# Patch embedding: the weights loaded six consecutive rows to a partition, and the patches turned in steps of six

### What is the reference?

```python
def _L0_tok_ref(images, W, b):
    PATCH = 16
    B, H, Wd, C = images.shape
    p = PATCH
    hp, wp = (H // p, Wd // p)
    x = images.reshape(B, hp, p, wp, p, C)
    x = x.transpose(0, 1, 3, 2, 4, 5)
    x = x.reshape(B, hp * wp, p * p * C)
    return jnp.einsum('bnd,de->bne', x, W) + b
...
h = _L0_tok_ref(x, L0_tok_W, L0_tok_b)
h = jnp.concatenate([jnp.broadcast_to(cls_tok, (h.shape[0], 1, h.shape[2])), h], axis=1)
h = h + _L0_attn_ref(_layernorm(h, axis=-1), ...)
h = h + _L0_ffn_ref(_layernorm(h, axis=-1), ...)
```

### Which lines change?

The weight's 768 rows are laid out so that partition p holds rows 6p to 6p+5 (before: rows p, p+128, ..., p+640), so one partition's share is one run of 4,608 bytes in DRAM instead of six runs of 768 bytes. To match, block k of a turned group takes the patch elements k, k+6, k+12, ... (24 bytes apart in the row) instead of 128 neighbouring ones.

```diff
                 for k in range(KC):
                     mm = pe.transpose(ps[:, 2 * (j % 2) + k // 4, (k % 4) * 128:(k % 4 + 1) * 128],
-                                      x_c[:, j, k * 128:(k + 1) * 128], ident[:, :])
+                                      x_c[:, j, :].rearrange("p (q k) -> p q k", k=KC)[:, :, k], ident[:, :])
                 mm.then_inc(xt_psum, 1)
...
-            act.dma_start(tokw_sb, tok_w.rearrange("(c p) d -> p c d", p=128)).then_inc(tokw_in, 16)
+            act.dma_start(tokw_sb, tok_w.rearrange("(p c) d -> p c d", p=128)).then_inc(tokw_in, 16)
```

### Where does the old version spend its time?

The page is one execution under the profiler, slowest core; times in us unless marked ns, Lnnn a source line. Parts: engine busy times, 40 slices in busy tenths (PEclk is TensorE's granted clock), DMA queues, the critical chain, the costliest instruction groups (busy, mean ns, idle before and its releaser), DMA issues.

```text
span 230.1 us, 4409 instructions
## 1 busy us (share of the span) xinstructions
PE 177.0 (77%) x1552; PEld 138.4 (60%) x1552; DVE 170.0 (74%) x439; ACT 134.9 (59%) x194; POOL 46.7 (20%) x71
## 2 busy tenths in 40 slices
PE   2799999897999631777936030999699999999960
PEld 2699985657999531766933030973456556566640
DVE  3587668997998899999588897835557766676640
ACT  0727853758799999994118312035756776777510
POOL 7503921600000000000000003375011112221111
PEclk9999999999555555598555555599999999999997
DMA  6979990002992000000019920022600000000000
GB/s 230 322 236 326 265 221 10 0 0 72 338 326 89 1 0 0 3 0 3 0 50 283 435 128 1 15 74 64 174 9 17 17 20 16 3 17 23 34 6 3
DMA packets 16790, 22.04 MB, mean 96 GB/s; under 512 B 1951, under 2 KB 15968, under 8 KB 16384
## 3 DMA queue, kind: packets, MB, share of 16 engines
q1 hardware_dynamic: 13616, 19.31, 27.2%
q0 software_dynamic: 992, 1.69, 2.2%
q10 hardware_dynamic: 2160, 0.75, 1.4%
HBM read 18.86 MB, written 3.24 MB: 96 GB/s over the span
## 4 chain that ended last, share of the span: by engine, by line
PE 51%; DVE 23%; ACT 13%; DMA 5%; issue 4%; POOL 2%; ACTq 1%; DVEq 0%; POOLq 0%
PE ps L805 10%; PE ps L543 7%; PE ps L783 7%; PE ps L650 5%; DMA area_d<-in_L_tok_W_dram 5%; PE ps L793 5%; ACT area_d L1464 4%; PE ps L778 4%; DVE small L936 3%; DVE small L935 3%; PE ps L636 3%; PE ps L685 3%; DVE small L930 2%; DVE small L931 2%; PE ps L532 2%
## 5 line engine op out<-in xcount | busy, mean ns | idle before, releaser
L1277 DVE TENSOR_TENSOR area_a<-ps,area_d 64x384 f32<-64x384 f32 x48 | 26.7, 556 | 10.3 <-PE ps L785 9.2
L805 PE MATMUL ps<-w_sb,area_a 128*64 x144 | 25.5, 327 | 2.0 <-issue 1.1
L807 PE MATMUL ps<-area_c,area_a 128*64 128x192 f32 x144 | 25.5, 327 | 0.0
L805 PEld LDWEIGHTS ps<-w_sb,area_a 128*64 128x64 f32 x144 | 19.6, 137 | 8.2 <-issue 6.1
L496 POOL DMA_INDIRECT out_dram<-area_a x12 | 11.7, 972 | 56.1 <-DVE area_a L1292 56.1
L668 PE MATMUL ps<-identb,area_a 96*102 96x96 bf16 x128 | 11.1, 257 | 12.9 <-ACT area_d L1464 10.7
L1555 ACT ACTIVATE area_a<-ps 128x768 f32<-128x768 f32 x12 | 9.7, 810 | 17.8 <-PE ps L793 17.8
L807 PEld LDWEIGHTS ps<-area_c,area_a 128*64 128x64 f32 x144 | 19.6, 137 | 0.0
L668 PEld LDWEIGHTS ps<-identb,area_a 96*102 96x102 bf16 x128 | 9.7, 170 | 14.4 <-ACT area_d L1464 11.5
L593 PE MATMUL ps<-w_sb,w_t 96*96 96x512 bf16 (+1 forms) x108 | 17.7, 313 | 0.6 <-POOL w_sb L465 0.6
L783 PE MATMUL ps<-w_sb,area_a 128*64 x48 | 18.1, 499 | 0.0
(11 more groups left out here) (246 smaller groups left out, 443.9 us busy)
## 6 DMA issues: line engine op xcount, KB each, us to landing
w_sb<-in_L_ffn_W_dram SPq DMA_DIRECT2D x6, 768.0 KB, 9.4
area_a<-in_x_dram SPq DMA_DIRECT2D x2, 1536.0 KB, 10.2
w_sb<-in_L_ffn_W_dram SPq DMA_DIRECT2D x2, 1536.0 KB, 12.9
area_d<-in_L_ffn_b_dram SPq DMA_DIRECT2D x1, 3072.0 KB, 14.7
w_rest<-in_L_ffn_W_dram SPq DMA_DIRECT2D x2, 768.0 KB, 15.3
slots<-area_c SPq DMA_DIRECT2D x1, 1176.0 KB, 7.5
area_a<-slots SPq DMA_DIRECT2D x1, 784.0 KB, 4.6
area_c<-in_L_ffn_b_dram SPq DMA_DIRECT2D x1, 768.0 KB, 8.2
```

Of the source, the lines that this page charges most:

```text
L805: pe.matmul(ps[unit(0), Y_BANK, 0:C], h_t[k][:, f, unit(0)], w2_sb[:, even, f, :], start=f == 0, stop=f == FC - 1)
L807: mm = pe.matmul(ps[unit(1), Y_BANK, 0:C], h_t[k][:, f, unit(1)], w2_odd[k][:, f, :], start=f == 0, stop=f == FC - 1)
L1277: v.tensor_tensor(g_sb[k][unit(u), a * FH:(a + 1) * FH], ps[unit(u), 2 * k + a, 0:FH], b1_rows[unit(u), e[u], a * FH:(a + 1) * FH], ALU.ad ...
```

### How long did it take before?

| | before |
|---|---|
| time, median of 3 runs | 233.53 us (232.55 to 234.03) |
| the profiled execution: time, span | 231.83 us, 230.1 us |
| granted TensorE clock, mean over the span | 0.816 |
| busy: PE matmul, PE weight load | 177.0 us (77%), 138.4 us (60%) |
| busy: VectorE, ScalarE, GpSimd | 170.0 us, 134.9 us, 46.7 us |
| queue of the images (q1): packets, MB | 13616, 19.31 |
| queue of the embedding weight (q10): packets, MB | 2160, 0.75 |

### What happened to the run time?

Run time went up by 1.1%.

The change made the kernel slower: 233.39 us (median of 22 runs, 231.17 to 236.17) against 231.51 us for the kernel before, timed beside it (22 runs, 228.24 to 234.17). The ratio is 1.0114, with a 95% interval of 1.008 to 1.0148; it leaves disturbed runs out on both sides, while the medians of all runs differ by 0.8%. The profiled executions say less than the medians, since single runs of either kernel spread over 5 to 6 us: the one after took 231.66 us (span 229.5), the one before 231.83 us (span 230.1).

The account below looks back on a forecast made before the run. The prediction took the chain from the embedding weight's load through TensorE's products and turns as the bound. From 233.5 us, -0.5 for the load and 0 for the turns gave 233.0 us, between 231.8 and 238.0 us.

Parts of the forecast that it names:

- the term of -0.5 us for the load: Start of the embedding stage: an earlier weight landing gains about half of TensorE's 0.99 us idle time, -0.5 us.
- The allowance: First images and first pack: the weight, sharing DMA engines, may delay them, so only about half of 0.99 us is gained.
- The turns, priced at 0: The embedding stage's 48 turns on TensorE, read 24 bytes apart: weight loads overlap turns, likeliest cost 0.
- The rival that the prediction named: Embedding turns: strided load twice as long, six turns 1.3 us, adding 5.2 us, 238.2 us; this or milder, chance about 0.3.
- the weight's landing did set the first product: Start of the embedding stage: the weight load takes 10.52 us and its landing sets the stage's start, first product at 11.45.
- What the stage lost reached the next one: After the embedding stage: later work follows TensorE, so the -0.5 us was expected to reach the kernel's end.

### Why was the prediction wrong?

The prediction said 233.0 us from 233.53, a gain of 0.5 us. The kernel became slower: 233.39 us against 231.51 us of the kernel before, timed anew beside it, 1.9 us between the medians and a ratio of 1.0114. That 233.39 lies near 233.0 is luck: the 233.53 us that the forecast started from was the median of three runs, and 22 runs of the same kernel gave 231.51.

**The step that failed is the term of -0.5 us for the load.** It took the 0.99 us that TensorE idled for the weight as the gain at most and expected half of it, allowing that the weight could delay the images. The allowance was too small: the whole gain was lost. The weight did land 2.1 us sooner (8.4 us after its issue instead of 10.5), but it was needed no sooner than 10.46 us, and the first images landed at 9.02 us, so that the first pack moved from 7.67 to 9.04 us. The first product therefore came at 11.62 us instead of 11.45. In the four profiles with the new load it came at 11.40 to 11.67 us, in the four with the old load into the unpadded tile at 11.03 to 11.48, so where 0.5 us was expected there was no gain. The new load is the main cause of the measured slowdown: with it alone, and the turns as before, the kernel took 233.31 us against 231.46 us, a ratio of 1.0141 (1.0079 to 1.0202).

**How the load delays the images** can be counted in the trace's DMA records, packets and KB that started in each microsecond, on the images' queue (q1) and the weight's (q10):

```
            3-4 us       4-5 us       5-6 us       9-10 us      10-11 us
before q1   26, 319 KB   32, 393 KB   32, 393 KB   200, 144 KB  122, 211 KB
       q10   6,   5 KB   27,  21 KB   32,  25 KB   195, 144 KB  123,  87 KB
after  q1   20, 246 KB   21, 258 KB   27, 332 KB   218, 167 KB  288, 258 KB
       q10  19,  88 KB   26, 120 KB   23, 106 KB   217,  35 KB  289,  43 KB
```

While both queues have work they take turns packet by packet, about one for one. A packet here is one run of the load: in the records between 4 and 6 us before, an image packet starts within 5 ns of the end of 98% of the weight's packets. An image packet is 12,288 bytes and took 460 ns in the median. A weight packet of 768 bytes took 36 ns beside it and costs the images little; one of 4,608 bytes took 178 ns, and the images fall from 393 to 258 KB in the same microsecond. If 16 DMA engines serve one packet of each in turn, these times give an estimate of 16 x 1000 / (460 + 36) = 32 image packets in a microsecond before and 25 after, near the 32 and the 20 to 27 that were counted. The larger load also starts earlier, with its first packet at 2.34 us instead of 3.62; how much of the images' delay comes from this head start and how much from the longer packets, no run separates.

Between 9 and 11 us the attention weights, in packets of 768 bytes, used to alternate with the embedding weight's and now alternate mostly with the tiny bias loads left on q10, in packets of 4 and 32 bytes, so that q10 moves 78 KB where it moved 230 and the two queues together 504 KB where it was 585. The second images and the attention weights land 1.5 to 1.9 us later as well. The Trainium skill, "DMA: Bandwidth & Descriptors", section "Queues, rings and completion order", says that each DMA engine serves the queues in rotation at the granularity of packets. By that rule larger packets take a larger share, and the trace agrees, with 32 packets against 32 between 5 and 6 us before. In the same place the Trainium skill has one packet hold typically some 9 to 17 descriptors (orders to move one piece of data each). In this trace the turns go from one run to the next, as said above, and the measurement decides.

**What the late images cost beyond their delay.** TensorE's warm-up ends at 7.8 to 8.3 us, shortly before the first turn came before, at 8.36. With the late images it idles there for 1.4 to 1.9 us. In the profile of the new load alone the granted clock was at the lower level (1.2 GHz) from 10.44 to 13.85 us, after 1.89 us of idle time, and six products took 3.27 us instead of 2.19. The profile of the change itself has the full clock there after 1.37 us of idle time, and so has that of the change with a padded weight tile, where TensorE idled for 1.61 us between two groups' turns. So this befalls some executions only; how many, no run counted, and that the idle time is the reason is argued, not shown. With 48 warm-up products instead of 36 the new load alone went from 233.31 to 232.39 us and the change from 233.39 to 232.81 us. Both pairs point the same way; neither difference is clear of the noise.

The late data also cost without any fall of the clock. With the new load alone and 48 warm-up products, all at the full clock, the stage still ended 0.58 us later than before, because the attention weights landed late and TensorE waited behind VectorE, which reduces them.

**The turns, priced at 0,** were mis-sized. Read 24 bytes apart, six turns take 0.78 us instead of 0.65. Six of the eight groups' turns stand between the first product and the stage's end, 6 x 0.13 = 0.78 us, and with the strided turns alone the stage ended 0.80 us later. In the kernel's time, 232.57 us against 231.28 us (ratio 1.0055, 0.9996 to 1.0115), this is not clear of the noise. The rival that the prediction named, strided turns twice as long for 5.2 us in all, had the right place but the wrong size: the turns became a fifth longer, and six groups stand in the way, not the eight it counted. The weight load went from 139 to 208 ns at its shortest, and most of that still hides behind the matmuls, since a turn became 22 ns longer (0.13 us for six). The Trainium skill, "SBUF — State Buffer", in its note on cachelines of 16 bytes, expects a penalty for reads so spread; the trace agrees, with the 69 ns between the two minima.

**The sum.** In the profile of the change the embedding stage ends 0.97 us later (34.27 against 33.30 us, read at VectorE's first work behind the last product): 0.17 from the first product and 0.80 from the turns. That is about half of the 1.9 us between the medians. The other half does not show in the stage of this one profile, and where it lies stays open. Two places are on record, both of the clock. One is the fall behind the idle time, told above. The other is the stretch from 45 to 50 us, where a granted clock of 0.66 instead of 1.00 cost 1.7 us. It was at 0.66 in all three profiles with strided turns and 36 warm-up products, in one of four with contiguous turns and 36, and in neither with 48. Nine profiles are too few to say that the strided turns bring it on.

The parts measured alone, 1.85 us for the load and 1.29 us for the turns, come to more than the 1.9 us of the whole, but each of the two ratios is uncertain by 0.6%, or 1.4 us. A part of it can be seen: in the kernels with the longer warm-up the strided turns moved the stage's end by only 34.33 - 33.88 = 0.45 us instead of 0.80. With contiguous turns TensorE waits 0.36 us for VectorE's layer-norm row at 22.45 us; with strided ones it comes to that place at 22.71 us and does not wait.

What held: the weight's landing did set the first product before. In the kernel with a seventh turn in every group the weight happened to land 0.43 us sooner, and the first product came 0.42 us sooner. What the stage lost reached the next one, with its first matmuls at 34.07 instead of 33.10 us. The loads of the expert weights, which wait for these loads, were issued 1.8 us later (17.61 instead of 15.80), but in neither profile does an engine wait for them.

### What carries over to other kernels?

A load made of longer runs took a larger share of the DMA engines from the load beside it. Before a load's packets are enlarged, ask which transfer is needed first: here the images were, since a weight that lands 2.1 us sooner could save at most the 0.99 us that TensorE waited for it. And where a warm-up fills just the time until data land, a later landing opens a gap behind which the clock fell in one profile here, so a longer warm-up is worth a try with it.

A layout that puts a stride on TensorE's stationary operand was not free here although the weight loads overlap the matmuls: the price was 0.13 us for every six turns.

### What did the runs show of the hardware?

- Two DMA queues with work took turns packet by packet, about one for one whatever the packets' sizes: 32 against 32 in a microsecond with packets of 12,288 and 768 bytes, 21 against 26 with packets of 12,288 and 4,608 bytes.
- A float32 128x128 weight load with elements 24 bytes apart took 208 ns at least instead of 139, and successive turns came every 130 ns (0.78/6) instead of 108.
- The clock of one and the same program was granted differently from execution to execution: from 45 to 50 us the mean was 1.00 in one profile of the kernel before and 0.66 in another. In that stretch alone this moved a profile by 1.7 us, about as much as the change did, so a change of 1% was not to be judged by the spans of two profiles.
- An issue of a small DMA held ScalarE's queue for 2 to 4 us. It was 2.08 us where the first load of that queue had runs of 4,608 bytes, 2.24 with runs of 768, and 3.98 with runs of 768 into a padded tile. In the last two kernels ScalarE's first copy came behind that issue, at 8.70 and 10.33 us.
